# Second product of the quantised ffn: four of eight magic passes on GpSimd, the residual two tiles at a time

**Profiler page.** The page is one execution under the profiler, slowest core; times in us unless marked ns, Lnnn a source line. Parts: engine busy times, 40 slices in busy tenths (PEclk is TensorE's granted clock), DMA queues, the critical chain, the costliest instruction groups (busy, mean ns, idle before and its releaser), DMA issues. The chain is left out here.

```text
span 1291.8 us, 25317 instructions
## 1 busy us (share of the span) xinstructions
PE 1161.7 (90%) x8357; PEld 875.0 (68%) x8357; DVE 917.2 (71%) x2043; ACT 849.7 (66%) x2409; POOL 530.3 (41%) x501
## 2 busy tenths in 40 slices
PE   5599999996895699999999999967999999959798
PEld 3578888884543477777777777744777777735476
DVE  3478787874752466666666668736999999769798
ACT  2477777772664456666666665526888888739897
POOL 3467677763223322222222222116888888600000
PEclk9799999998997799999999999988999999979899
DMA  3133333323885344333333342214424252200133
GB/s 104 49 104 98 108 95 95 102 82 121 276 209 159 110 82 142 117 115 115 117 117 117 117 119 87 74 57 137 145 71 146 69 151 69 63 9 1 33 103 127
DMA packets 131548, 135.98 MB, mean 105 GB/s; under 512 B 21225, under 2 KB 116127, under 8 KB 131295
## 3 DMA queue, kind: packets, MB, share of 16 engines
q1 hardware_dynamic: 123693, 115.19, 29.2%
q0 software_dynamic: 6816, 18.62, 5.5%
q10 hardware_dynamic: 914, 0.59, 0.2%
HBM read 84.43 MB, written 49.29 MB: 104 GB/s over the span
## 5 line engine op out<-in xcount | busy, mean ns | idle before, releaser
L1408 ACT ACTIVATE exp_h<-exp_ps_h,exp_b_now 128x256 f32<-128x256 f32 x312 | 129.1, 464 | 158.8 <-PE exp_ps_h L1348 155.0
L1322 POOL DMA_INDIRECT exp_xg<-xn,all_token_of x78 | 93.2, 1195 | 314.3 <-PE exp_ps_x L1335 293.3
L1348 PE MATMUL exp_ps_h<-exp_xhi,exp_w_now 128*128 128x256 bf16 x1248 | 214.6, 276 | 4.7 <-DVE exp_xlo L1439 4.7
L1793 ACT ACTIVATE a_z<-a_ps_sc,a_nmx 128x77 f32<-128x77 f32 x512 | 159.3, 366 | 33.6 <-DVE a_nmx L1895 33.6
L1348 PE MATMUL exp_ps_h<-exp_xlo,exp_w_now 128*128 128x256 bf16 x624 | 171.9, 276 | 0.0
L1515 DVE TENSOR_TENSOR exp_hlo<-exp_h,exp_hhi 128x512 bf16<-128x512 f32 x156 | 106.9, 692 | 81.2 <-ACT exp_hhi L1412 77.7
L1360 PE MATMUL exp_ps_y<-moe_w2s,exp_hhi 128*128 x624 | 147.4, 379 | 0.0
L1348 PEld LDWEIGHTS exp_ps_h<-exp_xhi,exp_w_now 128*128 128x128 bf16 x1248 | 123.4, 99 | 20.8 <-issue 5.3
L1793 ACT ACTIVATION_READ_ACCUMULATOR a_z<-a_ps_sc,a_nmx 128x1 f32 x512 | 126.9, 248 | 0.0
L1760 PE MATMUL a_ps_o<-a_v_now,a_phi 128*128 128x256 bf16 (+1 forms) x640 | 106.6, 273 | 2.3 <-DVE a_plo L1884 2.3
L434 PE MATMUL a_ps_vo<-a_pT,a_vblk 128*128 128x128 f32 (+1 forms) x704 | 88.5, 283 | 20.1 <-ACT a_pT L493 20.1
(11 more groups left out here) (241 smaller groups left out, 2772.0 us busy)
## 6 DMA issues: line engine op xcount, KB each, us to landing
a_stage<-in_L_ffn_W_dram SPq DMA_DIRECT2D x64, 256.0 KB, 3.2
y_slots<-exp_y SPq DMA_DIRECT2D x78, 128.0 KB, 1.7
fold_k<-route_kst SPq DMA_DIRECT2D x16, 308.0 KB, 4.3
fold_v<-route_vst SPq DMA_DIRECT2D x16, 308.0 KB
exp_job_in<-fold_k SPq DMA_DIRECT2D x14, 352.0 KB, 3.2
exp_job_in<-fold_v SPq DMA_DIRECT2D x14, 352.0 KB, 3.3
a_x<-in_x_dram SPq DMA_DIRECT2D x32, 128.0 KB, 2.8
x<-a_xo SPq DMA_DIRECT2D x32, 128.0 KB, 1.7
```

The lines of the kernel that those rows point to most:

```text
L1322: pool.indirect_dma_start(out=xg[:, v, u, :], out_offset=None, in_=xn_dram[:, :], in_offset=bass.IndirectOffsetOnAxis(ap=at.bitcast(U32), ...
L1348: mm = pe.matmul(ps_h[:, i, f % 2 * SLOT_T:(f % 2 + 1) * SLOT_T], w1_now[:, v, k, hl, f * P:(f + 1) * P], xx[:, k, :], start=(q == 0), sto ...
L1408: ins = act.activation(h[:, f, :], ps_h[:, i, f % 2 * SLOT_T:(f % 2 + 1) * SLOT_T], ACT.Gelu_apprx_tanh, bias=b1_now[:, v, f:f + 1])
L1793: ins = act.activation(z[:, u, h * KEYS:(h + 1) * KEYS], ps_sc[:, j, (h - SB[j][0]) * KEYS:(h - SB[j][0] + 1) * KEYS], ACT.Exp, bias=nmx[: ...
```

**Timings so far.**

| what | before |
|---|---|
| a steady group, 1245.12 to 1253.13 us | 8.01 us |
| ScalarE busy in it | 8.01 us |
| VectorE busy in it | 7.62 us |
| TensorE matmuls busy in it | 7.40 us |
| GpSimd busy in it | 0.00 us |
| granted TensorE clock in it | 1.00 |
| ScalarE magic pass, 3 chunks (1,536 elements a partition) | 1653 ns, x16 |
| ScalarE high half (512 elements) | 705 ns, x64 |
| VectorE magic pass, 2 chunks (1,024 elements) | 749 ns, x8 |
| store of one tile, 128 KB, issue to landing | 1.7 us, x32 |
| load of x for a group, 512 KB, issue to landing | 3.9 us |

**Computes.**

```python
def quantize_a16(x):
    amax = jnp.clip(jnp.max(jnp.abs(x)), 1e-08, None)
    scale = 32767.0 / amax
    x_q = jnp.clip(jnp.round(x * scale), -32768.0, 32767.0) / scale
    return _ste(x, x_q)
...
hidden = jax.nn.gelu(x_sim @ W_in_sim + b_in, approximate=False)   # 4096 x 1024
hidden_sim = quantize_a16(hidden)
out = hidden_sim @ W_out_sim + b_out                               # 4096 x 256
...
x = x + jnp.tanh(g_ffn[1]) * _L1_ffn_ref(...)
```

**Patch.** GpSimd makes the magic passes of chunks 0 to 3 of each group from the second on, in two passes of two chunks, and waits for nothing; ScalarE makes those of chunks 4 to 7, also two at a time, behind its high halves 4 and 6 instead of 2 and 5. VectorE makes no magic pass but that of chunks 0 and 1 of the first group; ScalarE then has chunks 2 to 7 of the first group in three passes. The residual and the store take two tiles each.

```diff
-            ACT_PARTS = ((DVE_F, 5), (5, FCH))
+            POOL_PARTS = ((0, 2), (2, 4))
+            ACT_PARTS = ((4, 6), (6, FCH))
...
-                        for r in range(G):
-                            sp.wait_ge(s["y_done"], (g - 1) * G + r + 1)
-                            sp.dma_start(out_dram[(g - 1) * GT + r * P:(g - 1) * GT + (r + 1) * P, :], y[:, 1 - v, r, :]).then_inc(stored[1 - v][r], 16)
+                        for r in range(0, G, 2):
+                            sp.wait_ge(s["y_done"], (g - 1) * 2 + r // 2 + 1)
+                            sp.dma_start(out_v[g - 1, :, r:r + 2, :], y[:, 1 - v, r:r + 2, :]).then_inc(stored[1 - v][r // 2], 16)
...
                 def high(g, v, f):
-                    if f < DVE_F:
-                        act.wait_ge(s["scaled_dve"], g + 1)
+                    if f < DVE_F and g == 0:
+                        act.wait_ge(s["scaled_dve"], 1)
+                    elif f < ACT_PARTS[0][0] and g > 0:
+                        act.wait_ge(s["scaled_pool"], 2 * (g - 1) + (1 if f < POOL_PARTS[0][1] else 2))
+                    elif f < ACT_PARTS[0][0]:
+                        act.wait_ge(s["scaled_act"], 1)
                     else:
-                        act.wait_ge(s["scaled_act"], len(ACT_PARTS) * g + (1 if f < ACT_PARTS[0][1] else 2))
+                        act.wait_ge(s["scaled_act"], 2 * g + (2 if f < ACT_PARTS[0][1] else 3))
...
                 act.wait_ge(s["magic_set"], 1)
-                scale(0, 0)
+                scale(0, DVE_F, ACT_PARTS[0][0])
...
                         if g == 0 and f == 2:
-                            scale(0, 1)
+                            scale(0, *ACT_PARTS[0])
+                        if g == 0 and f == 4:
+                            scale(0, *ACT_PARTS[1])
                         high(g, v, f)
-                        if has(g + 1) and f == 2:
-                            scale(g + 1, 0)
-                        if has(g + 1) and f == 5:
-                            scale(g + 1, 1)
+                        if has(g + 1) and f == 4:
+                            scale(g + 1, *ACT_PARTS[0])
+                        if has(g + 1) and f == 6:
+                            scale(g + 1, *ACT_PARTS[1])
...
-                    dve.scalar_tensor_tensor(out=y[:, w, r, :], in0=ps[:, w, r, 0:D], scalar=C.gate[:, 3:4],
-                                             in1=x[:, w, r, :], op0=ALU.mult, op1=ALU.add).then_inc(s["y_done"], 1)
+                        dve.wait_ge(stored[w][r // 2], 16 * (n - 1))
+                    dve.scalar_tensor_tensor(out=y[:, w, r:r + 2, :], in0=ps[:, w, r:r + 2, 0:D], scalar=C.gate[:, 3:4],
+                                             in1=x[:, w, r:r + 2, :], op0=ALU.mult, op1=ALU.add).then_inc(s["y_done"], 1)
...
                             low(g, v, f)
-                            if has(g + 1) and f == 5:
-                                scale(g + 1)
-                        if has(g - 1) and 2 <= f < 2 + G:
+                        if has(g - 1) and f in (2, 4):
                             residual(g - 1, 1 - v, f - 2, n + v)
...
+            @block.gpsimd
+            def _(pool):
+                def scale(g, i):
+                    part = group(g, *POOL_PARTS[i])
+                    pool.tensor_scalar(part, part, h_scale[:, 0:1], MAGIC, ALU.mult, ALU.add).then_inc(s["scaled_pool"], 1)
+
+                for g in range(1, NG):
+                    for i in range(2):
+                        scale(g, i)
```

More of the change, by code:

```diff
@@ L2103, in ffn @@
             DVE_F = 2
-            ACT_PARTS = ((DVE_F, 5), (5, FCH))
+            POOL_PARTS = ((0, 2), (2, 4))
+            ACT_PARTS = ((4, 6), (6, FCH))
             ps = m.ps("ps", [P, 2, G, 512])
-            names = ("magic_set", "scaled_act", "scaled_dve", "hi_done", "lo_done", "o_done", "y_done")
+            names = ("magic_set", "scaled_act", "scaled_dve", "scaled_pool", "hi_done", "lo_done", "o_done", "y_done")
             s = {n: m.sem(n) for n in names}
             x_in = [m.sem(f"x_in{i}") for i in range(2)]
-            stored = [[m.sem(f"stored{v}_{r}") for r in range(G)] for v in range(2)]
+            stored = [[m.sem(f"stored{v}_{r}") for r in range(2)] for v in range(2)]
             block = ctx.enter_context(nc.Block())
             x3_v = x3_dram.rearrange("(g r p) d -> g p r d", r=G, p=P)
+            out_v = out_dram.rearrange("(g r p) d -> g p r d", r=G, p=P)
             def run(eng, step):
@@ L2148, in _ @@
                 for v in range(2):
-                    for r in range(G):
+                    for r in range(2):
                         sp.wait_ge(stored[v][r], 16 * NG // 2)
@@ L2153, in _, with scale @@
             def _(act):
-                def scale(g, i):
-                    part = group(g, *ACT_PARTS[i])
+                def scale(g, f0, f1):
+                    part = group(g, f0, f1)
                     act.activation(part, part, ACT.Identity, bias=magic[:, 0:1],
@@ L2203, in residual @@
                     if has(g - 2):
-                        dve.wait_ge(stored[w][r], 16 * (n - 1))
-                    dve.scalar_tensor_tensor(out=y[:, w, r, :], in0=ps[:, w, r, 0:D], scalar=C.gate[:, 3:4],
-                                             in1=x[:, w, r, :], op0=ALU.mult, op1=ALU.add).then_inc(s["y_done"], 1)
+                        dve.wait_ge(stored[w][r // 2], 16 * (n - 1))
+                    dve.scalar_tensor_tensor(out=y[:, w, r:r + 2, :], in0=ps[:, w, r:r + 2, 0:D], scalar=C.gate[:, 3:4],
+                                             in1=x[:, w, r:r + 2, :], op0=ALU.mult, op1=ALU.add).then_inc(s["y_done"], 1)
                 dve.memset(magic[:, :], MAGIC).then_inc(s["magic_set"], 1)
@@ L2230, in step @@
                             if f == 0 and has(g - 2):
-                                pe.wait_ge(s["y_done"], (g - 2) * G + r + 1)
+                                pe.wait_ge(s["y_done"], (g - 2) * 2 + r // 2 + 1)
                             pe.matmul(ps[:, v, r, 0:D], hhi[:, v, f, r * P:(r + 1) * P], C.wo_q[:, f, :],
```

**Outcome.** Run time stayed within half a per cent, down by 0.29%.

The first comparison gave 1287.9 us (median of 7 runs, 1287.15 to 1289.7) against 1292.5 us before, a ratio of 0.9971 with a 95% interval of 0.9958 to 0.9984. A second one, of the same kernel, gave 1290.81 us (median of 11 runs) against 1292.63 us, a ratio of 0.9986 (0.9977 to 0.9995). The change makes the kernel faster, by 0.05 to 0.42% over both intervals, and the two differ by 2.8 us in how much.

The account below looks back on a forecast made before the run. ScalarE was taken to bound the second product. Group 0's 0.85 us, six groups' 5.7 us and a little in the last gave 6.5 to 8 us; less tail and stalls, net 6.6 us: 1285.8 us, range 1284.0 to 1289.2.

Parts of the forecast that it names:

- What sets the pace: Second product: ScalarE never rests, 8.02 us a group; magic passes of 1,024 elements bring it to 7.07 us, level with TensorE.
- What VectorE needs: Second product: VectorE, busy 7.6 us, loses a 0.75 us magic pass and pairs four residuals into two: about 6.8 us.
- is empty here: Second product: GpSimd has no work of its own, so it can take magic passes at 4.2 to 7.3 us a group.
- should not be waited for: Second product: GpSimd, at 4.2 to 7.3 us a group, may run ahead by a group, so no engine waits for it.
- The price of a GpSimd pass: GpSimd's magic pass in the second product: 2.1 to 3.7 us for 1,024 elements, from its TENSOR_TENSOR rate and 918 ns row.
- The named way to the other side: Second product: GpSimd's pass takes about 4.6 us, pacing 9.2 us a group, kernel near 1299 us; chance of slower 0.08.
- The tail and the stalls: Kernel's end: 0.5 us taken back for the larger last store; stalls between nearly level engines: perhaps another 0.5 us.
- ScalarE's terms: Second product: group 0 gains about 0.85 us on ScalarE, six more groups 0.95 us each at most, 5.7 us.

**Why the prediction was right in direction and too large in size.**

The forecast was 1285.8 us, a net gain of 6.6 us, with a range of 1284.0 to 1289.2 us. The main cause of the smaller gain: the magic passes (scaling and rounding of the hidden values) that moved to GpSimd are not free for VectorE, whose low halves (the instructions that make the second of TensorE's two bf16 operands) are held up by each such pass for 0.82 to 0.86 us. The stage, from VectorE's first instruction of the second product to the end, took 72.73 us before. With the whole change in place it takes 70.99 us; with the change in place but GpSimd's fourteen passes cut from 1,024 to 8 elements it takes 66.4 us. So without GpSimd's data the change is worth 6.3 us, GpSimd gives 4.6 us of it back, and 1.7 us are left. The pairing of residual and store made the stage 0.37 us shorter alone, in one trace, and its time was the same within the noise (ratio 0.9985 to 1.0004).

- **What sets the pace.** It was said that ScalarE, busy without a break at 8.02 us a group, bounds the stage, and that with 1,024 in place of 1,536 elements a pass it needs 7.07 us. Measured: 7.17 us (passes 1.13 us from start to start, high halves 0.61 us). The mechanism was right and the size a little too good: 0.85 us a group in place of 0.95 us, and in the first group ScalarE needed 10.72 us in place of the 10.3 us forecast, against 11.15 us before.
- **What VectorE needs.** It was said that two paired residuals of 0.7 us and no magic pass bring it to 6.8 us a group; the terms named, 7.62 - 0.75 - 4 x 0.48 + 2 x 0.7, give 6.35 us. The paired residual takes 0.74 us, 0.66 us from start to start, and once GpSimd has finished VectorE runs at 6.6 us a group. Right for that part of the stage alone.
- **GpSimd "is empty here" and "should not be waited for".** This is the step that failed. Nobody waits for its semaphores, indeed: its fourteen passes ran one behind the other in the first 21 us of the stage, far ahead of their readers. But it was counted as a separate engine, whose only way to hurt was to be late. A low half reads two tiles from SBUF, and in this burst it takes 1.45 us on average in place of 0.67 us. With the second operand taken from PSUM and all of GpSimd's work left in, the low half took 742 ns on average and the stage 66.7 us.
- **The price of a GpSimd pass.** It was put at 2.1 to 3.7 us for 1,024 elements, the upper end from 918 ns for 256 elements, a row of two instructions; the other row, 2248 ns for 1,232 elements, would give 1.87 us and not 2.1 us as the lower end. Measured: 1.11 us for 1,024 elements where nothing holds it up, 266 ns for 8. The named way to the other side, a pass of 4.6 us that makes GpSimd the pace, was thus far off: the danger lay in whom a pass stops, not in its length.
- **Where the delay stays.** In the burst the thirteenth low half ends 21.2 us into the stage, and 15.5 us into it with the passes of 8 elements: 5.6 us late. Behind the burst TensorE works without a break at 7.0 us a group, hardly faster than the 7.17 us that ScalarE would have set, and wins back about 1 us in six groups. The rest, 4.6 us, is final.
- **The tail and the stalls.** Half a microsecond was taken off for each. From the last residual's start to the end the kernel took 4.12 us before and 4.14 us after, so the larger last store costs nothing net. With the passes of 8 elements ScalarE ended 5.7 us sooner into the stage than before, which leaves no room for stalls beside 0.43 + 6 x 0.85 = 5.5 us, and what follows it took 7.7 us in place of 8.4 us. So the forecast's net gain of 6.6 us is close to those 6.3 us partly by luck: ScalarE's terms were about 1 us too large, and the 1 us taken off was not lost.

The forecast of 1285.8 us thus describes a kernel in which GpSimd disturbs nobody; with the passes of 8 elements the kernel measured 1286.29 us. The changed kernel gave 1287.9 us at first, with work ahead of the stage that was done 2.9 us early in the profiled execution, and 1290.81 us over eleven further runs, 1.8 us below the kernel before, about what the stage itself gained. The first time lies within the forecast's range for a reason that the forecast didn't give, by luck; the second lies above it.

The Trainium skill has the rule that the forecast left out. Its page "SBUF — State Buffer", section "Who interferes with whom", states that a VectorE instruction with two SBUF inputs contends with a GpSimd instruction that reads SBUF, because its second input comes through the read interface that the two engines share. This case's traces agree: 1.45 us on average against 0.67 us with both inputs in SBUF, 742 ns with one of them in PSUM. The same section states that a VectorE instruction with at most one SBUF input, outside the two-port modes, does not contend; the paired residual (PSUM and SBUF) took 0.74 us in the burst as outside it. VectorE's own magic pass, with one tensor input in SBUF, was not clear of GpSimd, 1.33 us in place of 0.75; whether it ran in such a mode is not shown by any run here.

Spreading the passes is no remedy: with GpSimd held to two passes a group the burst was gone, VectorE needed 7.6 to 8.45 us a group, and the stage took 71.28 us.

**What to carry to other kernels.**

Before work goes to an idle GpSimd, look at what VectorE does in the same stretch: if its instructions read two SBUF operands, each GpSimd pass over SBUF costs VectorE nearly its own data time (0.82 to 0.86 us for 1,024 elements a partition here), whether or not anybody waits for it. A gain of a few microseconds in a kernel of 1.3 ms is to be read from the length of the changed stage in the traces: it was 70.99 us both times, while the medians of the same kernel, 1287.9 and 1290.81 us, differed by 2.9 us.

**What the runs showed of the hardware that was not expected.**

- GpSimd's TENSOR_SCALAR with two operations on float32 takes 266 ns for 8 elements and 1113 ns for 1,024 (medians), 0.83 ns an element; its TENSOR_TENSOR took 2248 ns for 1,232. The Trainium skill's page "GPSIMD Engine Reference", section "Elementwise — side-by-side cycle accounting", puts bodies of at most two operations at 1.03 cycles an element. An estimate from that figure and the 1.2 GHz of the same page is 0.86 ns, and the trace's 0.83 ns is close to it.
- While GpSimd's fourteen passes run one behind the other, both engines fall into one rhythm of 1.52 us: VectorE's 0.66 us plus some 0.86 us of a pass. The pass itself is stretched from 1113 to a median of 1544 ns, less than the 0.66 us of a low half, so part of its time that is not data lies beside VectorE's work.
- VectorE's own magic pass, with one tensor input in SBUF, was stretched too: 1.33 us beside the first full GpSimd passes (1.34 us when the same kernel ran again), 0.75 us with none beside it. In the kernel whose low halves read PSUM it took 0.75 us and the GpSimd pass beside it 1648 ns in place of 1113. So one SBUF input alone does not keep an instruction clear of GpSimd; why this one is not clear, while the low half with one SBUF operand is, no run here shows.
- The granted TensorE clock hardly explains the loss. It was 0.50 (1.2 GHz) for the first 7.6 us of the stage, and there four matmuls took 0.85 us from start to start in place of 0.44; it had fallen 2.6 us ahead of the stage, after some 2 us in which TensorE had next to no work. But with the passes of 8 elements it was 0.50 for as long (7.7 us), and that stage was the shorter one by 4.6 us. In the changed kernel it was 1.00 (2.4 GHz) from 1225 us on, and TensorE had no work left over: it was waiting for low halves.
